# A three-part change to the last layer of a four-layer graph network: attention scores inside the normalization, tile splits, and the final layer norm

### Which function is being tuned?

```python
x = _layernorm(x + L2(x))                    # the normalization the scores move into
h = x @ W.T + b
node_s1, node_s2 = h @ a1, h @ a2
z = node_s1[src] + node_s2[dst]
edge_e = exp(-leaky_relu(z, 0.2))
h_prime = segment_sum(edge_e[:, None] * h[dst], src, 3125)
mu = mean(h_prime, -1); var = mean(square(h_prime - mu), -1)
h_norm = (h_prime - mu) * rsqrt(var + 1e-5) * ln_w + ln_b
x = _layernorm(x + elu(h_norm))              # the output
```

### Which lines change?

In `norm_linear` of the last normalization, the score vectors are made from the weights (`W a1`, `W a2`) on VectorE, the weights and the bias are centred by their mean over the outputs, and each group of tiles gets four one-column products (second score) and one 512-column product with the first vector replicated (first score on every partition), which ScalarE copies out. The score block and its way through DRAM are gone, six count rows are gathered there and not eight, and the product banks are four and not six. In `by_src` the last two tiles are cut in pieces. In the last block the sums, now centred already, are transposed by TensorE and the second pass multiplies by a diagonal of `ln_w`; the last root and scaling are done in two parts; stores go out from the queues of SP and ScalarE by turns. A line of "..." stands where lines are left out.

```diff
     h_tab = dram("h_tab", (NP, D))
-    s1_tab = dram("s1_tab", (1, NP))
     deg_tab = dram("deg_tab", (1, NP))
...
-    R, EARLY = 9, 8
+    R, EARLY, EARLY_GAT = 9, 8, 6
     counts = [area(k * NP, NP) for k in range(R)]
...
-    def norm_linear(loads, joined, work3, scale_of=None, h_table=False, counts_to=None):
+    def norm_linear(loads, joined, work3, scale_of=None, h_table=False, counts_to=None, early=EARLY, scores=None):
...
             turned = [stages[:, k * 512:(k + 1) * 512] for k in range(2)]
+            RINGP = 4 if scores else 6
+            if scores:
+                vectors, scored, row_out = fresh(ph, "vectors", "scored", "row_out")
+                a_both, steep_n, flat_n, gap_cols, flat_cols, apart, vrep, v_col, c_col = scores
             with nc.Block() as block:
...
                 def _(pool):
-                    for v in range(EARLY if counts_to else 0):
+                    for v in range(early if counts_to else 0):
                         count_rows(v, counts_to)
...
                 def _(act):
+                    def score_rows(g):
+                        lo, hi = QUADS[g]
+                        act.wait_ge(scored, g + 1)
+                        nc.scalar.activation(steep_n.rearrange("p (q t) -> p t q", t=NT)[:, lo:hi, :], bank[6][:, 0:(hi - lo) * P].rearrange("p (t q) -> p t q", q=P),
+                                             ACT.Identity, bias=c_col[:, 0:1], scale=-1.0).then_inc(row_out, 1)
+
                     for n in range(last + 1):
...
                             act.wait_ge(tr_done, n)
-                            later(act, mm_done, n - 2)
+                            later(act, scored if scores else mm_done, n - 2)
                             nc.scalar.copy(turned[(n - 1) % 2][:, 0:(hi - lo) * D], bank[(n - 1) % 2][:, 0:(hi - lo) * D]).then_inc(copied, 1)
+                        if scores and n > 1:
+                            score_rows(n - 2)
+                    if scores:
+                        score_rows(last - 1)
...
                             later(pe, w_in, 16 * len(loads))
+                            if scores:
+                                pe.wait_ge(vectors, 1)
                         pe.wait_ge(copied, g + 1)
-                        later(pe, evac, g - 5)
+                        later(pe, evac, g - RINGP + 1)
                         for t in range(lo, hi):
-                            ins_ = nc.tensor.matmul(bank[2 + g % 6][:, (t - lo) * D:(t - lo + 1) * D], turned[g % 2][:, (t - lo) * P:(t - lo + 1) * P], wgt[:, 0:D], start=True, stop=True)
+                            ins_ = nc.tensor.matmul(bank[2 + g % RINGP][:, (t - lo) * D:(t - lo + 1) * D], turned[g % 2][:, (t - lo) * P:(t - lo + 1) * P], wgt[:, 0:D], start=True, stop=True)
                         ins_.then_inc(mm_done, 1)
+                        if scores:
+                            for t in range(lo, hi):
+                                nc.tensor.matmul(bank[7][:, t:t + 1], turned[g % 2][:, (t - lo) * P:(t - lo + 1) * P], v_col[:, 1:2], start=True, stop=True)
+                            later(pe, row_out, g)
+                            nc.tensor.matmul(bank[6][:, 0:(hi - lo) * P], vrep, turned[g % 2][:, 0:(hi - lo) * P], start=True, stop=True).then_inc(scored, 1)
...
                         dve.wait_ge(mm_done, g + 1)
-                        nc.vector.tensor_tensor(skip3[:, lo:hi, :], bank[2 + g % 6][:, 0:(hi - lo) * D].rearrange("p (t d) -> p t d", d=D),
+                        nc.vector.tensor_tensor(skip3[:, lo:hi, :], bank[2 + g % RINGP][:, 0:(hi - lo) * D].rearrange("p (t d) -> p t d", d=D),
                                                 bias[:, 0:D].unsqueeze(1).to_broadcast([P, hi - lo, D]), ALU.add).then_inc(evac, 1)
...
                         scale_of(link)
+                    def score_vectors():
+                        dve.wait_ge(w_in, 16 * len(loads))
+                        both = a_both.rearrange("p (k d) -> p k d", d=D)
+                        apart3 = apart.rearrange("p (k d) -> p k d", d=D)
+                        for of, to in ((wgt, v_col), (bias, c_col)):
+                            link(nc.vector.tensor_tensor(apart3, of[:, 0:D].unsqueeze(1).to_broadcast([P, 2, D]), both, ALU.mult))
+                            link(nc.vector.tensor_reduce(to, apart3, AX_X, ALU.add))
+                        link(nc.vector.tensor_scalar(c_col[:, 0:1], c_col[:, 0:1], -1.0, None, ALU.mult))
+                        link(nc.vector.tensor_scalar(vrep, ones[:, :], v_col[:, 0:1], None, ALU.mult))
+                        for of, mean_ in ((wgt, apart[:, 0:1]), (bias, apart[:, 1:2])):
+                            link(nc.vector.tensor_reduce(mean_, of[:, 0:D], AX_X, ALU.add))
+                            link(nc.vector.tensor_scalar(mean_, mean_, -1.0 / D, None, ALU.mult))
+                            ins_ = nc.vector.tensor_scalar(of[:, 0:D], of[:, 0:D], mean_, None, ALU.add)
+                            if of is wgt:
+                                link(ins_)
+                        ins_.then_inc(vectors, 1)
+                        dve.wait_ge(vectors, 1)
+
                     for n in range(last + 3):
...
                             spread_of(n - 1)
+                        if scores and n == 2:
+                            score_vectors()
                         if n < last:
...
                             scaled(n - 1)
+                    if scores:
+                        dve.wait_ge(scored, last)
+                        link(nc.vector.tensor_scalar(gap_cols, bank[7][:, 0:NT], c_col[:, 1:2], -0.8, ALU.add, ALU.mult))
+                        link(nc.vector.tensor_scalar(flat_cols, bank[7][:, 0:NT], c_col[:, 1:2], -0.2, ALU.add, ALU.mult))
+                        dve.wait_ge(row_out, last)
+                        link(nc.vector.tensor_scalar(flat_n, steep_n, 0.2, None, ALU.mult))
...
+    pieces_to = lambda n: n + max(n - (NT - 2), 0) * (len(PIECES) - 1)
     PIECES = [(0, 1024), (1024, 2048), (2048, 2560), (2560, 3072), (3072, NP)]
...
                 def _(pool):
-                    for v in range(EARLY, NT + 5):
+                    for v in range(EARLY_GAT if attention else EARLY, NT + 5):
                         later(pool, mm_done, v - R + 1)
...
                         dve.wait_ge(cin[(n + 5) % R], 16 * ((n + 5) // R + 1))
-                        if attention and n < NT - 1:
+                        if attention and n < NT - 2:
                             nc.vector.tensor_tensor(own, upto, own, ALU.subtract).then_inc(diff, 1)
...
                                 nc.vector.tensor_tensor(own[:, lo:hi], upto[:, lo:hi], own[:, lo:hi], ALU.subtract).then_inc(diff, 1)
-                                dve.wait_ge(diff, n + k + 1)
+                                dve.wait_ge(diff, pieces_to(n) + k + 1)
                                 nc.vector.scalar_tensor_tensor(own[:, lo:hi], e_buf[n % 2][:, lo:hi], 3e38, own[:, lo:hi], ALU.min, ALU.mult).then_inc(own_ready, 1)
...
                             between[n]()
-                    dve.wait_ge(own_ready if attention else diff, NT - 1 + len(PIECES) if attention else NT)
+                    dve.wait_ge(own_ready if attention else diff, pieces_to(NT) if attention else NT)
...
                     for n in range(NT):
-                        pe.wait_ge(own_ready if attention else diff, n + 1)
+                        pe.wait_ge(own_ready if attention else diff, pieces_to(n) + 1 if attention else n + 1)
                         for lo in range(0, NP, 512):
-                            if attention and n == NT - 1:
-                                pe.wait_ge(own_ready, n + 1 + [lo < hi for _, hi in PIECES].index(True))
+                            if attention and n >= NT - 2:
+                                pe.wait_ge(own_ready, pieces_to(n) + 1 + [lo < hi for _, hi in PIECES].index(True))
                             ins_ = nc.tensor.matmul(psum[:, lo:min(lo + 512, NP)], feat[:, n * D:(n + 1) * D], counts[n % R][:, lo:min(lo + 512, NP)],
...
                             (a12[:, 0:D], a["L3_a"][:, 0:D].to_broadcast([P, D])), (a12[:, D:], a["L3_a"][:, D:].to_broadcast([P, D])),
-                            (lnwb[:, 0:D], a["L3_ln_w"].to_broadcast([P, D])), (lnwb[:, D:], a["L3_ln_b"].to_broadcast([P, D]))], plus_x, work3, counts_to=gat_in)
+                            (lnwb[:, 0:D], a["L3_ln_w"].to_broadcast([P, D])), (lnwb[:, D:], a["L3_ln_b"].to_broadcast([P, D]))], plus_x, e_buf[1].rearrange("p (t d) -> p t d", d=D), counts_to=gat_in, early=EARLY_GAT,
+                scores=(a12, steep, flat, s2_gap, s2_flat, e_buf[0][:, 0:256], e_buf[0][:, 256:384], e_buf[0][:, 400:402], e_buf[0][:, 402:404]))
     hh = area(8 * NPF, NPF)
...
     g_flat = area(0, NPF)
-    with ExitStack() as ph:
-        step, s_ready, s1_out, s1_in = fresh(ph, "gat_step", "s_ready", "s1_out", "s1_in")
-        with nc.Block() as block:
-            @block.sync
-            def _(sp):
-                sp.wait_ge(s_ready, 1)
```

(79 more changed lines are left out.)

### Where does the old version spend its time?

The page is one execution under the profiler, slowest core; times in us unless marked ns, Lnnn a source line. Parts: engine busy times, 40 slices in busy tenths (PEclk is TensorE's granted clock), DMA queues, the critical chain, the costliest instruction groups (busy, mean ns, idle before and its releaser), DMA issues. The chain is left out here.

```text
span 7368.1 us, 52378 instructions
## 1 busy us (share of the span) xinstructions
PE 3449.0 (47%) x13922; PEld 2171.5 (29%) x13922; DVE 4050.4 (55%) x5309; ACT 1566.7 (21%) x3305; POOL 4165.2 (57%) x4238
## 2 busy tenths in 40 slices
PE   4556565664566565684233334323333422333456
PEld 3445444453455444542011111111111101111223
DVE  5556666664666666675344444434555344445498
ACT  1111111111111111102222222222222222222223
POOL 2556555635565656435766664766665676667321
PEclk7666666675666666786556656555565655556577
DMA  3455555534555555374223232322322222323242
GB/s 100 133 154 159 149 156 155 158 96 138 152 166 152 160 154 157 93 276 109 86 88 93 93 95 70 97 81 91 97 94 88 81 87 83 93 92 98 98 152 89
DMA packets 542429, 877.90 MB, mean 119 GB/s; under 512 B 85288, under 2 KB 383761, under 8 KB 534092
## 3 DMA queue, kind: packets, MB, share of 16 engines
q0 software_dynamic: 167776, 479.21, 21.8%
q1 hardware_dynamic: 374376, 395.35, 17.1%
HBM read 553.75 MB, written 320.47 MB: 119 GB/s over the span
## 5 line engine op out<-in xcount | busy, mean ns | idle before, releaser
L1330 POOL DMA_INDIRECT big<-h_tab,big x2352 | 2245.3, 955 | 1147.8 <-issue 824.1
L598 POOL DMA_INDIRECT big<-kv_tab,big x1664 | 1625.5, 977 | 1185.6 <-DVE big L808 663.4
L1376 PE MATMUL psum<-big 128*128 128x512 f32 x1176 | 1057.8, 1052 | 2255.7 <-ACT big L1353 1292.5
L1413 DVE TENSOR_TENSOR psum<-psum,big 128x1024 f32<-128x1024 f32 x294 | 556.1, 1892 | 1761.4 <-remote 1278.6
L1376 PEld LDWEIGHTS psum<-big 128*128 128x128 f32 x1176 | 333.0, 313 | 2818.8 <-ACT big L1353 1427.8
L1347 ACT COPY big<-big 128x1024 f32<-128x1024 f32 x294 | 567.4, 1930 | 2514.8 <-DVE big L1396 2030.9
L725 PE MATMUL psum<-big 128*128 128x128 bf16 x1408 | 568.7, 404 | 952.4 <-ACT big L679 479.1
L769 PE MATMUL psum<-big 128*128 128x136 f32 x3328 | 777.4, 392 | 184.9 <-DVE big L839 81.4
L679 ACT COPY big<-psum 125x128 f32<-125x128 f32 x1408 | 376.5, 267 | 2042.6 <-PE psum L725 818.0
L769 PEld LDWEIGHTS psum<-big 128*128 128x128 f32 x3328 | 668.7, 281 | 247.1 <-issue 205.3
L803 DVE TENSOR_TENSOR big<-psum,big 128x512 f32<-128x512 f32 x416 | 286.7, 689 | 804.1 <-remote 632.7
(11 more groups left out here) (392 smaller groups left out, 3376.1 us busy)
## 6 DMA issues: line engine op xcount, KB each, us to landing
run_tab<-big SPq DMA_DIRECT2D x294, 512.0 KB
snap_tab<-big SPq DMA_DIRECT2D x176, 448.0 KB
item_tab<-big SPq DMA_DIRECT2D x208, 272.0 KB
big<-loc_tab SPq DMA_DIRECT2D x104, 512.0 KB
big<-h_tab,big POOLq DMA_INDIRECT x2352
big<-kv_tab,big POOLq DMA_INDIRECT x1664
snap_tab<-big SPq DMA_DIRECT2D x176, 52.0 KB
kv_tab<-big SPq DMA_DIRECT2D x12, 512.0 KB, 2.6
```

Of the source, the lines that this page charges most:

```text
L598: nc.gpsimd.indirect_dma_start(out=kv_ring[:, b % SLOTS, k, :], out_offset=None, in_=kv_tab, in_offset=bass.IndirectOffsetOnAxis(ap=src_it ...
L1330: nc.gpsimd.indirect_dma_start(out=got[j % RING][:, k * D:(k + 1) * D], out_offset=None, in_=h_tab, in_offset=bass.IndirectOffsetOnAxis(ap ...
L1376: ins_ = nc.tensor.matmul(bank[2 * (j % DEEP) + k][:, :], ea_T[j % DEEP], w_blocks[:, k * 512:(k + 1) * 512], start=True, stop=True)
L1413: nc.vector.tensor_tensor(by_feature(msg[j % DEEP]), by_feature(msg[j % DEEP]), got[j % RING].rearrange("p (t f) -> p f t", f=D), ALU.add) ...
```

### How long did it take before?

| what | value |
|---|---|
| time, median of 3 (lowest, highest) | 7398.97 us (7388.78, 7423.69) |
| the profiled execution's own time | 7369.88 us |
| its span | 7368.1 us |
| granted TensorE clock over the span | 0.64 |
| busy: PE, DVE, ACT, POOL | 3449.0, 4050.4, 1566.7, 4165.2 us |
| L1669, the first instruction of the last attention loop, starts | 7033.69 us |
| L1883, the lift that opens the last block, starts | 7305.69 us |

### What was expected?

The prediction took the serial chain of stages in the last 0.4 ms to set the end. Savings of 3 + 3 + 5 + 4 = 15 us from 7399 gave 7384 us, range 7369 to 7401.

### Did it help?

The kernel needs nearly the same time, 0.26% less.

The kernel after takes 7377.64 us (median of 17 runs) against 7397.04 us before (17 runs beside them): 19.4 us less, ratio 0.9974 with a 95% interval of 0.9964 to 0.9985. The two profiled executions can't be compared by their spans (7385.6 us after, 7368.1 before), since the 7.0 ms ahead of the change moved the other way between them (6973.9 us before, 7017.4 after). Stretches cut out of the traces can.

What follows compares the result with a forecast made beforehand.

Steps and rivals of the forecast that it cites:

- forecast of a small gain: Whole kernel: about 15 us saved, 0.2% of the whole; a time within 0.5% had chance 0.88.
- Scores: Last normalization to attention loop: about 27.9 us removed, work added in the normalization, net about 3 us saved.
- 18 us for the score products: Normalization, TensorE: eight more weight-bound passes (2 us) and one 512-column product (0.9 us) per group, six groups and a bit.
- The rest of the added work: Normalization: some 5 us for weight vectors on VectorE before the first product, and about 2 us for a last rescaling.
- VectorE idle for 8.63 us: Ahead of the score stage: VectorE's 8.63 us standstill is the block's end waiting for eight early count gathers.
- The strongest way to slower: Normalization: TensorE's lower clock makes groups cost 5 us more, not 3; score part loses 20 us, 7407 us; slower: 0.04.
- Last tiles: End of attention loop: tile 23 in pieces lets TensorE start about 3.5 us earlier; 3 us saved.
- Ending, transposes in place of centring products: Last block: 25 centring products of 12.16 us become transposes of about 6.7 us; 5 us saved.
- Stores, 4 us from a head start and a second queue: Kernel's end: split root starts scaling about 3 us sooner, two queues add a little; 4 us saved.

### Why the forecast of a small gain held, and which of its terms did not

**The main cause of the measured 19.4 us is the ending (the last tiles of the attention loop and the last block), some 12 us of it in every profiled execution; the moved scores add between 0.5 and 16 us, by the clock that TensorE is granted in the normalization.** With the ending alone put into the kernel before, the kernel was 11.1 us faster (ratio 0.9988, 0.9974 to 1.0001): the attention loop took 267.8 us where three kernels with the old ending took 269.0, 270.7 and 272.0 (mean 270.6), the last block 53.2 where they took 62.4 each. That is 2.8 and 9.2 us. Five traces of kernels with the new normalization gave 43.9, 46.6, 46.7, 58.9 and 59.3 us from its start to the loop (mean 51.1) against 59.8 and 60.1 with the old one: 8.9 us on average. Together 20.9 us, beside 19.4 measured. How often an unprofiled run has the high clock there stays open, so the split of the 19.4 us rests on these means. The timed runs do not settle it: with the scores moved alone the kernel was 3.7 us faster by the medians, ratio 0.9996 with an interval of 0.998 to 1.0012.

That the forecast of 15 us came close is in part luck. For the ending it had 3 + 5 + 4 = 12 us and 12.0 came, but out of 2.8 + 7.7 + 1.5. For the scores it had 3 us, a sum for a clock that does not move.

- *Scores: 28 us removed, 25 added, net 3.* The sum was nearly right for one state of the clock only. At 0.50 (1.2 GHz) the net was 0.5 and 0.9 us (59.3 and 58.9 against 59.8). The big term in it, 18 us for the score products, measured 17: with all but one one-column product of each group left out, at the same clock, the stretch took 42.2 us. The rest of the added work, put at 7 us, came to 10 by that kernel (42.2 against the 59.8 - 27.9 left when the old score stage is gone). Per group the sizes inside it were off: the one-column products took 1.71 us and the 512-column one 2.06 at this clock, where about 2 and 0.9 were put, yet groups lay only 2.7 us further apart (7.02 against 4.28). The step that failed was an unstated one, that the clock is that of the kernel before: in three of five traces it rose to 1.00 (2.4 GHz) within the normalization, the distance of two groups fell from 7.02 us to 4.03, and 13 to 16 us were gained.
- *VectorE idle for 8.63 us because the block waits for the early gathers.* Right. The block ended when GpSimd's drain, its wait at the end of the block, did, 35.5 us after the drain's start. With six gathers and not eight in the kernel before, the score block came 33.2 us after the normalization's start and not 40.6, and the whole kernel took 7332.1 us against 7341.4 (ratio 0.9985, 0.997 to 0.9999). That one number, which is part of the change, shortened the stretch to the loop by 7.6 us; what the moved scores give on top of it on average is not shown (52.3 us with it alone, 51.1 as the mean of the five with the scores moved). It also means that before the change a faster normalization gains nothing: in the kernel with the ending alone the clock rose in the normalization, and VectorE merely idled 10.57 us in place of 8.63.
- *The strongest way to slower, the score passes at TensorE's lower clock.* Wrongly built. It took the rows of before (2.08 us for a group's product, 1.06 us for four transposes) as the higher clock and stretched them; the windows of the kernel before show a granted clock of 0.50 from the normalization's start to the loop. Its lower clock was already in the sum, and the stretch never took longer than before. Its own sum does not close either: 40 us of growth against 27.9 us removed loses 12 us, and a loss of 20 needs 48 us of growth.
- *Last tiles: 3 us.* Measured 2.8 on average, but 1.2 to 4.2 by the clock of the old kernel: TensorE's last 28 passes there took 13.98, 12.65 and 11.01 us in three traces, with a granted clock of 0.58, 0.79 and 1.00 between 15 and 7 us ahead of the last block. The 3 us are thus the gain for a middling clock. With the pieces TensorE no longer ends late; it waits for VectorE's pieces and ends 0.9 us after it, in place of 3.1 to 6.1.
- *Ending, transposes in place of centring products: 5 us.* Undersized, for the same reason as the rival above: 25 transposes took 4.67 us at a granted clock of 0.64 and 3.09 us at 1.00, not 6.7, since the row they were sized from was at 0.50. From the start of the last block to its first scaling it went from 16.9 us to 9.2 on average, 7.7 us less.
- *Stores, 4 us from a head start and a second queue.* Oversized: from the last mean to the end it went from 21.8 us to 20.3 on average, 1.5 less. The head start came, 2.4 us at the first store, but from there to the end the kernel then took 17.6 to 18.7 us in place of 17.3. With all stores on one queue the tail was 20.7 us, so the second queue gave nothing. Each store has 125 rows, and while they ran the sixteen transfer engines were 3 tenths busy at 129 GB/s or less; cut into 112 and 13 rows the same bytes went at up to 309 GB/s and the tail took 13.4 us.

The Trainium skill, in "Trainium Kernel Development and Optimization", section Key Constraints, has it that transfers issued from several engines run on the same 16 DMA engines and that issuing from several saves the sequencer's issue time only. The time from the last mean to the end, 20.7 us with one queue and 19.6 to 20.7 with two, agrees.

The Trainium skill, in "DMA: Bandwidth & Descriptors", section "Why a DMA increments its semaphore by 16 and not by 1", has a transfer spread over the largest number of engines up to 16 that divides the outer dimension of both sides. By it, as an estimate, 125 rows go to 5 engines and 112 to 16. The busy shares of 3 tenths and of 8 to 9 agree.

The Trainium skill, in "TensorE: Matmul & The Clock Gate", section "What's actually happening", has the clock set by how busy TensorE has been lately. The fill of idle TensorE with 22 products agrees: the clock rose ahead of the first weight product in both traces of it (0.75 and 0.83 on average up to it, where it was 0.50). But without the fill the new normalization had it at 0.50 throughout in two traces and rising in three, and with the old, lighter normalization it rose in two of three. What tips it here was not found. That it waits for the end of the gather traffic was ruled out (with eight gathers it rose while 344 GB/s were still flowing).

### What carries over to other kernels?

Before adding up TensorE rows, look at the granted clock of the stretch they come from, and give a sum at each of the two levels; here the same normalization differed by 15 us between executions (43.9 and 58.9), and whole times of 7.4 ms hide that. A block that ends with transfers of GpSimd under way lasts until they land, so count them against the block's arithmetic before placing them there. When stores set the end, look at the DMA share before adding queues: a share of 0.3 led here to the row count of 125, and cutting by rows gave 7.2 us where the second queue gave nothing.

### What did the runs show of the hardware that was not expected?

- Identical instructions with the clock at 0.50 throughout, or at 1.00 from 26.6 us on: 59.28 against 46.64 us for the same stretch. In the kernel before TensorE worked for 32 us, 18.82 us of them busy with products, and was held at 0.50 all the while:

```profile
6973.90:7005.80 31.90, 18.82 (x75) 15.75 (x75) 22.68 (x67) 14.55 (x64) 7.98 (x8) 0.50 0.84 350
```

and with the scores moved alone even the busiest stretch stayed there:

```profile
6974.40:7007.10 32.70, 26.55 (x92) 19.99 (x91) 11.96 (x35) 11.92 (x34) 0.00 (x0) 0.50 0.12 50
```

- A one-column product costs nearly what a 128-column one does: 1.71 against 2.08 us for eight passes at 0.50, 0.95 against 1.16 at 1.00.
- Seven stores of 125 rows (1.6 MB) kept the end of the kernel waiting at 129 GB/s or less; cut into 112 and 13 rows they reached 309 GB/s, and from the first store to the end 11.4 us passed in place of 18.6, at twice the number of issues.
